# One feed-forward product scheme rearranged: running sums held in PSUM banks behind ScalarE copies, x rounded on ScalarE, sums and differences of h on VectorE

## What was changed

In the scheme of seven products, the running sums U1 and U2, which VectorE formed in SBUF from a bank and a tile, are now formed by TensorE: ScalarE copies a finished bank into the bank of the next product, and that product is accumulated on top of it. The order of the products and their banks change for this. Rounding x (`round_x`) goes from VectorE to ScalarE, in four chunks. The last sum of h and the splits of four blocks of h go from GpSimd to VectorE, and so do the additions that began x2; the blocks swap their halves of the queries (`queries_of`). The order of calls on VectorE and ScalarE changes: the first two additions of the outputs come ahead of the sums and splits of h, and on ScalarE the rounding of x takes the place of `bias_x1`, which moves behind `round_h(0)`.

```diff
--- before.py
+++ after.py
@@ -45,9 +45,12 @@
 
 
 
+
+
+
 W11, W12, W22, S1, S2, S3, S4 = range(7)
-PRODUCTS = [(W11, 0, 0, False), (S1, 1, 1, False), (S2, 2, 2, False), (S3, 3, 3, False),
-            (W12, 0, 0, True), (W22, 1, 3, True), (S4, 2, 1, True)]
+PRODUCTS = [(W11, 0, 0, False), (S1, 1, 1, False), (S2, 2, 2, True), (W12, 0, 0, True),
+            (S3, 3, 3, True), (S4, 2, 1, True), (W22, 1, 3, True)]
 
 
 PLACES = [0, 1, 3, 2, 0, 1, 2]
@@ -154,6 +157,9 @@
         def block_of(t, i, j):
             return t[:, 2 * i:2 * i + 2, HALVES[j]]
 
+        def queries_of(t, i, j):
+            return t[:, 2 * i:2 * i + 2, HALVES[1 - j]]
+
         def as_block(t):
             return t.rearrange("p (c q) -> p c q", c=2)
 
@@ -162,9 +168,8 @@
         w2_whole = [block_of(w2T, 0, 0), block_of(w2T, 1, 0), block_of(w2T, 1, 1)] + w2_sums
 
 
-        h_first, h_next = as_block(inv_sum[:, :]), block_of(hT, 0, 1)
-        h_whole = [block_of(hT, 0, 0), h_first, h_first, h_next, block_of(hT, 1, 0), block_of(hT, 0, 0), block_of(hT, 1, 1)]
-        u1, u2, u3 = as_block(probs[:, 2, :]), as_block(probs[:, 0, :]), as_block(probs[:, 1, :])
+        h_first, h_second, h_third = as_block(attnT[:, :]), as_block(inv_sum[:, :]), queries_of(hT, 0, 1)
+        h_whole = [queries_of(hT, 0, 0), h_first, h_second, h_third, queries_of(hT, 1, 0), queries_of(hT, 0, 0), queries_of(hT, 1, 1)]
 
 
         k_kept = nc.dram_tensor("k_kept", (BATCHES, 3, PROJ, KEYS), fp32, kind="Internal").ap()
@@ -190,10 +195,11 @@
 
 
         out_banks = [odds, late[1], late[0], odds]
-        wo_banks = [late[0], late[1], early[2], odds]
-
-
-        half_banks = [[late[0], evens, odds, late[1]], [early[2], early[0], early[3], early[1]]]
+        wo_banks = [early[2], early[3], late[1], odds]
+        down_banks = [early[0], early[1], late[1], late[0]]
+
+
+        half_banks = [[evens, odds, early[2], early[3]], [late[1], early[0], early[1], late[0]]]
 
 
         masks_loaded = sem("masks_loaded")
@@ -287,11 +293,9 @@
         h_late_split = sem("h_late_split")
         x1_biased = sem("x1_biased")
         corner_begun = sem("corner_begun")
+        side_begun = sem("side_begun")
         u1_copied = sem("u1_copied")
-        u2_done = sem("u2_done")
-        u3_done = sem("u3_done")
-        x2_begun = sem("x2_begun")
-        corner_done = sem("corner_done")
+        u2_copied = sem("u2_copied")
         down_mm = sem("down_mm")
         x2_done = sem("x2_done")
         late_score_mm = sem("late_score_mm")
@@ -510,35 +514,14 @@
 
             def split_x(n, p):
 
-                pool.wait_ge(x_rounded, n)
                 for c in range(CHUNKS):
+                    pool.wait_ge(x_rounded, CHUNKS * (n - 1) + c + 1)
                     nc.gpsimd.tensor_tensor(xT_lo[:, c, :], xT[p][:, c, :], xT_hi[:, c, :].bitcast(fp32), SUB).then_inc(x_split, 1)
                 pool.wait_ge(x_split, CHUNKS * n)
 
             def step(pair, p, has_late=True, has_early=True, first=False, has_next=True):
                 b = 2 * pair + p
                 a = b + 1
-
-                def split_late_h(n):
-
-                    place = PLACES[n]
-                    pool.wait_ge(h_rounded, 7 * b + n + 1)
-                    nc.gpsimd.tensor_tensor(as_block(hT_lo[:, place, :]), h_whole[n], as_block(hT_hi[:, place, :]).bitcast(fp32), SUB).then_inc(h_late_split, 1)
-
-                def sum_last_h():
-
-                    pool.wait_ge(h_summed, 3 * b + 3)
-                    pool.wait_ge(h_split, 3 * b + 1)
-                    nc.gpsimd.tensor_tensor(block_of(hT, 0, 0), block_of(hT, 1, 0), h_next, SUB).then_inc(h_last_summed, 1)
-
-                def begin_x2(n, i, j):
-                    if n == 0:
-                        pool.wait_ge(u2_done, b + 1)
-                    nc.gpsimd.tensor_tensor(block_of(x2T, i, j), u2, block_of(x1T, i, j), ADD).then_inc(x2_begun, 1)
-
-                def finish_corner():
-                    pool.wait_ge(u3_done, b + 1)
-                    nc.gpsimd.tensor_tensor(block_of(x2T, 1, 1), block_of(x2T, 1, 1), u3, ADD).then_inc(corner_done, 1)
 
                 if not has_late:
                     for c in range(CHUNKS):
@@ -565,16 +548,9 @@
                     for j in range(2):
                         nc.gpsimd.memset(v_home[3][j], 1.0).then_inc(group_ones_set, 1)
                 if has_late:
-                    split_late_h(2)
-                    sum_last_h()
                     pool.wait_ge(keys_rounded, b + 1)
                     nc.gpsimd.tensor_tensor(keys_lo[:, :], keys[p][:, :], keys_hi[:, :].bitcast(fp32), SUB).then_inc(keys_split, 1)
                     pool.wait_ge(keys_split, b + 1)
-                    for n in range(4, 7):
-                        split_late_h(n)
-                    begin_x2(0, 1, 0)
-                    begin_x2(1, 0, 1)
-                    finish_corner()
                 if has_early:
                     for c in range(CHUNKS):
                         pool.wait_ge(x1_rounded, CHUNKS * a + c + 1)
@@ -681,8 +657,22 @@
                     nc.scalar.copy(as_block(hT_hi[:, PLACES[n], :]), h_whole[n]).then_inc(h_rounded, 1)
 
                 def copy_u1():
+
                     act.wait_ge(down_mm, 7 * b + 1)
-                    nc.scalar.copy(u1, as_block(early[0][:, :])).then_inc(u1_copied, 1)
+                    nc.scalar.copy(down_banks[2][:, :], down_banks[0][:, :]).then_inc(u1_copied, 1)
+
+                def copy_u2():
+                    if has_next:
+                        act.wait_ge(q_rows_split, a + 1)
+                    if not first:
+                        act.wait_ge(out_done, CHUNKS * (b - 1) + 3)
+                    act.wait_ge(down_mm, 7 * b + 3)
+                    nc.scalar.copy(down_banks[3][:, :], down_banks[2][:, :]).then_inc(u2_copied, 1)
+
+                def round_x():
+                    act.wait_ge(x_loaded[p], 16 * (pair + 1 + p))
+                    for c in range(CHUNKS):
+                        nc.scalar.copy(xT_hi[:, c, :], xT[p][:, c, :]).then_inc(x_rounded, 1)
 
                 def bias_x1():
                     for c in range(CHUNKS):
@@ -770,14 +760,15 @@
                 relu(0)
                 if first:
                     round_w2(6)
-                bias_x1()
+                if has_next:
+                    round_x()
                 if not first:
                     round_late_probsT(b - 1)
                 if has_early:
                     copy_maxima()
                 relu(1)
                 round_h(0)
-                round_h(1)
+                bias_x1()
                 relu(2)
                 if has_early:
                     for i in range(4):
@@ -786,6 +777,7 @@
                 if has_early:
                     for i in range(4, HEADS):
                         exp(i)
+                round_h(1)
                 round_h(2)
                 if has_early:
                     part_evens()
@@ -796,8 +788,10 @@
                 if has_next:
                     round_q(a + 1, late[0])
                 copy_u1()
-                for n in range(4, 7):
-                    round_h(n)
+                round_h(4)
+                round_h(5)
+                copy_u2()
+                round_h(6)
                 if has_early:
                     round_attn(0)
                     round_attn(1)
@@ -866,7 +860,7 @@
                 def round_x():
 
                     dve.wait_ge(x_loaded[p], 16 * (pair + 1 + p))
-                    nc.vector.tensor_copy(xT_hi[:, :, :], xT[p][:, :, :]).then_inc(x_rounded, 1)
+                    nc.vector.tensor_copy(xT_hi[:, :, :], xT[p][:, :, :]).then_inc(x_rounded, CHUNKS)
 
                 def maxima(i):
                     t, half = i % TILES, i // TILES
@@ -883,20 +877,31 @@
 
                     if n == 0:
                         dve.wait_ge(h_done, CHUNKS * b + 2)
-                        nc.vector.tensor_tensor(h_first, h_next, block_of(hT, 0, 0), SUB).then_inc(h_summed, 1)
+                        nc.vector.tensor_tensor(h_first, h_third, queries_of(hT, 0, 0), SUB).then_inc(h_summed, 1)
                     elif n == 1:
                         dve.wait_ge(h_done, CHUNKS * b + CHUNKS)
-                        dve.wait_ge(h_split, 3 * b + 2)
-                        nc.vector.tensor_tensor(h_first, block_of(hT, 1, 1), h_next, SUB).then_inc(h_summed, 1)
+                        nc.vector.tensor_tensor(h_second, queries_of(hT, 1, 1), h_third, SUB).then_inc(h_summed, 1)
                     else:
                         dve.wait_ge(h_summed, 3 * b + 2)
-                        nc.vector.tensor_tensor(h_next, h_first, block_of(hT, 0, 0), ADD).then_inc(h_summed, 1)
+                        nc.vector.tensor_tensor(h_third, h_second, queries_of(hT, 0, 0), ADD).then_inc(h_summed, 1)
 
                 def split_h(n):
 
                     dve.wait_ge(h_rounded, 7 * b + n + 1)
                     place = PLACES[n]
```

(109 more changed lines are left out.)

## What the kernel has to compute

```python
Qh, Kh, Vh = heads(x @ W_q), heads(ctx @ W_k), heads(ctx @ W_v)
attn = softmax(einsum('bqhd,bkhd->bhqk', Qh, Kh) / 4)
X = x + einsum('bhqk,bkhd->bqhd', attn, Vh).reshape(b, 512, 128) @ W_o
h = relu(X @ w1.T + b1)
x2 = h @ w2.T + b2 + X
weights = softmax(x2 @ ctx^T)          # per batch, 512 x 120
out = x2 + weights @ ctx
```

## Where the time went without the edit

| | before |
|---|---|
| median of three runs | 763.26 us |
| the profiled execution | 756.29 us, its span 754.5 us |
| PE busy | 684.0 us (91%) |
| DVE busy | 543.8 us (72%) |
| ACT busy | 370.9 us (49%) |
| POOL busy | 400.8 us (53%) |
| mean granted TensorE clock | 0.986 of full speed |
| chain of waits, by engine | PE 51%, DVE 31%, issue 11%, ACT 2% |
| load of x (1 MB), issue to landing | 5.5 us, the median |
| ScalarE cast of 128x512, a block of h | 0.622 us |

### Profiler output for the unedited kernel

How to read it: one execution, slowest core, us unless ns; L and a number is a source line. 1 busy time by engine, 2 the same in 40 slices (tenths; PEclk the granted TensorE clock), 3 DMA queues, 4 the chain that set the end, 5 groups by cost and what they waited for, 6 DMA issues and landing times.

```text
span 754.5 us, 12660 instructions
## 1 busy us (share of the span) xinstructions
PE 684.0 (91%) x4236; PEld 566.2 (75%) x4236; DVE 543.8 (72%) x759; ACT 370.9 (49%) x755; POOL 400.8 (53%) x302
## 2 busy tenths in 40 slices
PE   6998989989899898989989898998989899899887
PEld 5885877859678685967868587786858778687877
DVE  5674966768697775868778586877859677786754
ACT  5645454453545535354553535445354544537351
POOL 3758755457364654736365474536637553561724
PEclk9999999999999999999999999999999999999999
DMA  9793424324262442425234142523415252341011
GB/s 327 236 272 118 114 71 149 100 76 103 97 150 69 132 115 72 107 97 150 69 123 123 57 121 97 146 74 118 119 53 136 84 151 82 106 89 57 12 58 56
DMA packets 43216, 84.71 MB, mean 112 GB/s; under 512 B 11345, under 2 KB 23073, under 8 KB 39577
## 3 DMA queue, kind: packets, MB, share of 16 engines
q1 hardware_dynamic: 42761, 83.64, 38.1%
q10 hardware_dynamic: 432, 0.77, 0.3%
HBM read 50.96 MB, written 33.18 MB: 112 GB/s over the span
## 4 chain that ended last, share of the span: by engine, by line
PE 51%; DVE 31%; issue 11%; ACT 2%; POOL 1%; DMA 1%; DVEq 1%; SPq 0%; POOLq 0%
PE late L1098 9%; PE late L1100 8%; PE late L1099 8%; PE evens L1306 7%; DVE hT_lo L899 6%; DVE swapped_sum L968 4%; DVE attnT_lo L983 4%; DVE x2T L987 4%; PE early L1189 3%; PE odds L1233 2%; PE evens L1233 2%; DVE inv_sum L972 2%; PE early L1290 2%; PE early L1212 1%; DVE probs L917 1%
## 5 line engine op out<-in xcount | busy, mean ns | idle before, releaser
L515 POOL TENSOR_TENSOR xT_lo<-xT,xT_hi 128x512 fp32r<-128x512 f32 x60 | 92.9, 1577 | 122.5 <-DVE xT_hi L869 122.5
L1098 PE MATMUL late<-x1T_hi,w1T_hi 128*128 128x512 f32 x256 | 107.4, 420 | 33.1 <-DVE x2T L987 32.9
L1290 PE MATMUL early<-hT_hi,w_hi 128*128 128x256 f32 x448 | 128.0, 286 | 7.9 <-DVE probs L922 6.1
L1290 PE MATMUL early<-hT_lo,w_hi 128*128 128x256 f32 x448 | 126.7, 283 | 0.0
L1290 PE MATMUL early<-hT_hi,w_lo 128*128 128x256 f32 x448 | 126.6, 283 | 0.0
L581 POOL TENSOR_TENSOR x1T_lo<-x1T,x1T_hi 128x512 fp32r<-128x512 f32 x64 | 79.7, 1280 | 46.2 <-ACT x1T_hi L741 46.2
L1100 PE MATMUL late<-x1T_hi,w1T_lo 128*128 128x512 f32 x256 | 103.4, 404 | 0.0
L1099 PE MATMUL late<-x1T_lo,w1T_hi 128*128 128x512 f32 x256 | 103.4, 404 | 0.0
L1290 PEld LDWEIGHTS early<-hT_hi,w_hi 128*128 128x128 f32 x448 | 85.7, 191 | 10.6 <-issue 7.8
L1098 PEld LDWEIGHTS late<-x1T_hi,w1T_hi 128*128 128x128 f32 x256 | 50.4, 197 | 49.3 <-DVE x2T L987 39.7
L1290 PEld LDWEIGHTS early<-hT_lo,w_hi 128*128 128x128 f32 x448 | 85.8, 192 | 0.6
(11 more groups left out here) (211 smaller groups left out, 1543.6 us busy)
## 6 DMA issues: line engine op xcount, KB each, us to landing
outT_dram<-x2T SPq DMA_DIRECT2D x64, 256.0 KB, 2.1
xT<-xT_dram SPq DMA_DIRECT2D x15, 1024.0 KB, 5.5
q_stack<-q_kept SPq DMA_DIRECT2D x30, 384.0 KB, 5.8
q_kept<-wo SPq DMA_DIRECT2D x30, 256.0 KB, 2.3
late_keysT<-ctxT_dram SPq DMA_DIRECT2D x17, 240.0 KB, 2.6
q_kept<-wq SPq DMA_DIRECT2D x15, 256.0 KB, 2.8
keys<-ctx_dram SPq DMA_DIRECT2D x16, 240.0 KB, 6.5
k_stack<-k_kept SPq DMA_DIRECT2D x30, 90.0 KB, 2.4
```

Of the source, the lines that this page charges most:

```text
L515: nc.gpsimd.tensor_tensor(xT_lo[:, c, :], xT[p][:, c, :], xT_hi[:, c, :].bitcast(fp32), SUB).then_inc(x_split, 1)
L1098: nc.tensor.matmul(out, w_hi, m_hi, start=first and n == 0, stop=False)
L1290: result = nc.tensor.matmul(out, w[:, factor, cols], h[:, place, rows], start=not adds and m == 0 and c == 0 and k == 0, stop=c == 1 and k ...
```

## Measured

New time over old: 0.9605, so faster.

The changed kernel takes 732.91 us, the median of four runs (732.1 to 735.2), against 763.73 us before: the ratio is 0.9605, 95% interval 0.9558 to 0.9652.

What follows compares the result with a forecast made beforehand. TensorE sets the time (91% busy), idling mostly at the fourth up-product and output projection. 1.9 us won minus 1.2 us lost gives 0.7 us in each of 14 steps, about 10 us: 753 us, range 737 to 774.

Steps and rivals of the forecast that it cites:

- First step: Fourth up-product: with the output additions first on VectorE, about 2.3 us of TensorE's 2.35 us wait per step go.
- Second step: ScalarE: rounding x waits for its load and holds ScalarE until about 463, delaying the exponentials; 1.9 us of gain are kept.
- Third step: Behind: new VectorE work ahead of the merge of the heads, last product waiting for x2; 1.2 us lost per step.
- Fourth step: VectorE: GpSimd's silence shortens splits, division and attention's split, about 3.5 us in all, against 3.4 us of added operations.
- The sum: Whole step: 1.9 - 1.2 = 0.7 us gained in each of 14 steps, about 10 us.
- the 0.4 us given back to ScalarE's exponentials: ScalarE: rounding x makes the exponentials later, so of about 2.3 us won in front 1.9 us are kept.
- the loss behind: Work ahead of the merge of the heads and the last product's wait for x2: 1.2 us lost per step.

## Review

### Why the prediction had the side right and the size wrong

**The main cause.** Before the change TensorE waited 2.35 us in every step, at the last of the four up-products (h = relu(X @ w1.T)), for the first two output additions (`out`), which stood on VectorE behind the rounding of x, a sum and two splits of h; after it the wait is gone (32.9 us in all became 0.8 us). What takes it away is the new order of the work around the output additions on VectorE and ScalarE together: the additions come first, and the rounding and the split of the first sum of h come last. The kernel before with this order, and a tile of its own for the second sum of h so that the split can wait, took 738.6 us against 763.0 us, a ratio of 0.9675 (0.9613 to 0.9738), where the whole change has 0.9605.

Parts of the order do not do it on the kernel before. With the additions moved on VectorE alone it took 754.6 us against 760.5 us, as TensorE then waited for the exponentials; with the rounding of the first sum of h put behind four exponentials too, 757.2 against 766.1 us, as TensorE then waited 2.1 us a step for the third addition. The changed kernel without the new place of that rounding on ScalarE took 802 us or more, as TensorE then waited for the exponentials (43.0 us in an execution of 815 us). The weightiest single piece is the late split of the first sum: the changed kernel with x rounded on VectorE again and x, a split and a sum back ahead of the additions, but this split still behind them, waited 0.8 us a step there and took 732.8 us, the time of the whole change. The late rounding and split alone, with all else as before, were not tried.

**First step: 2.3 us of wait go in front, as the additions come first. Right in size.** The stretch from the first four scores to the fourth up-product fell from 3.20 to 0.85 us, by 2.35 us. But the forecast put all of it down to the additions coming first; about 1.6 us of it go when only the split of the first sum of h moves behind them, in the changed kernel with x rounded on VectorE and a split and a sum still ahead.

**Second step: ScalarE gives part of it back, so that 1.9 us are left. Wrong in the steady loop.** The forecast had the rounding of x wait for its load and hold the exponentials, 0.4 us a step. It does wait, 2.17 us in the step shown, but in the steady loop TensorE never waits for exponentials: the change also moved the rounding of the first sum of h behind them, a line of the diff whose worth the forecast did not count. The load of x reaches TensorE another way, by the row of maxima, which ScalarE copies behind the rounding of x and which the scores need: 6.3 us of wait in the first step of the loop, which became 4.7 us longer, and 2.1 us in four later steps together.

**Third step: 1.2 us lost at the seven products and the output projection. Right in its sign, too large.** The seven products went from 11.26 to 12.07 us, the output projection from 2.86 to 2.75 us: 0.7 us lost. The last product waits 1.35 us a step for an addition of x2, a wait that the forecast named. The price of the moved work is more than this difference shows: with the four late splits and the last sum of h back on GpSimd the changed kernel took 717.7 us, 15 us less, with 10.96 us for the seven products. That part of the change alone costs half as much as the whole gains.

**Fourth step: a quieter GpSimd gives VectorE about 3.5 us a step. Too small in all, and wrong in whom it was due to.** The division went from 1004 to 425 ns and the split of the attention from 1207 to 417 ns, two of each a step; the split of the first sum went from 1685 to 685 ns and the two other splits that VectorE had before from 1416 to 655 ns: 2 x 0.58 + 2 x 0.79 + 1.0 + 2 x 0.76 = 5.3 us. With the late splits and the last sum back on GpSimd the division took 491 ns, the split of the attention 416 ns and the split of the first sum 685 ns, so it was hardly their leaving that paid. The splits in front are short because GpSimd's split of x now ends before them, at 452.22 us where the first of them starts at 452.89 us; the split of the attention because the additions for x2 have left GpSimd; the first division had run beside a late split of h, which in that kernel is nearly over when the division comes. The Trainium skill, "SBUF — State Buffer", section "Who interferes with whom", has a VectorE instruction with two SBUF inputs contend with a GpSimd instruction that reads SBUF, and one with at most one SBUF input, outside VectorE's 2-port modes, not. The trace agrees: the additions that read a bank stayed at 0.68 to 0.69 us throughout.

**What the sum left out: the clock.** Before the change the granted clock of TensorE was at half (1.2 of 2.4 GHz) six times between 60 and 700 us, for 3.4 us each, each time in or just ahead of the fourth up-product: once in the first step of the loop and five times at the wait of 2.35 us (busy us, matmuls, granted clock, DMA share and GB/s of single microseconds of the kernel before):

```profile
111.00:112.00 1.00, 0.00 (x0) 1.00 0.00 0
112.00:113.00 1.00, 0.24 (x1) 1.00 0.00 0
113.00:114.00 1.00, 1.00 (x4) 0.61 0.85 318
114.00:115.00 1.00, 1.00 (x4) 0.50 0.55 207
```

That is why the mean of the fourth up-product was 3.49 us where its median was 2.96 us. After the change it is 2.93 us, and from 100 to 700 us the clock is never below full. In other runs of the kernel before, 756 to 770 us, the mean clock is by and large lower where the time is longer: 0.984 at 756.1 us, 0.969 at 769.2 us; the runs of the changed kernel have 0.992 to 0.995. So in this loop the wait of 2.35 us cost about 0.5 us a step more than its length in the profiled execution (3.49 - 2.96), and the forecast priced it at its length and the clock at nothing.

**The sum, and what failed in it.** Forecast: 1.9 - 1.2 = 0.7 us a step, 10 us in all. Measured: 2.35 - 0.7 = 1.65 us in medians, and 2.29 us in means, 44.44 to 42.15 us, the rest being mostly the clock. So three terms failed, all to the same side: the 0.4 us given back to ScalarE's exponentials did not come (by the maxima 0.2 us a step came, in the mean), the loss behind was 0.7 and not 1.2 us, and the clock, 0.5 us, was left out. Thirteen steps give 29.8 us, less 4.7 us for the first step and 1.1 us at the end, with 0.2 us won ahead of it. The other 7 us between the two medians are there because the profiled execution of before, 756.3 us, was quicker than its median. The forecast was a small difference of two large terms, and the lower end of its range was only 26 us below the time before, less than the wait in front that the same page showed (32.9 us).

**What stays open.** With the new order alone the products wait 1.7 us a step for a running sum that VectorE forms; in the changed kernel that wait is absent and they take 12.07 instead of 12.60 us. Whether the copies into the banks or VectorE's shorter operations did this was not tried apart. Nor was the share of the clock measured by itself.

### What to carry to other kernels

When an engine in front waits for one operation, look at everything that stands ahead of it on the releasing engine, and then at what waits for the work that you push behind: here a move on VectorE alone only sent the wait on to ScalarE's exponentials. Work that is moved to a fuller engine is paid at the next place where that engine is last, even when each operation runs faster there. When two large terms nearly cancel in a forecast, the range has to be as wide as either of them.

### What the runs showed of the hardware

The length of a wait alone did not tell whether TensorE's clock fell to half. In the kernel before, the clock fell to half at five of the 14 waits of 2.35 us. With the additions moved on VectorE alone nearly every step has such a fall (mean clock 0.968), although its waits, 0.9 and 0.5 us in the step shown, are shorter than the one they replaced. And with the new order alone a wait of 1.7 us stands in every step, at the seven products, and the clock is 0.998 over the whole run.

A VectorE operation with two inputs in SBUF that began while GpSimd ran a 128x512 operation ended a fixed time after GpSimd's, by the trace. In the kernel before, between 100 and 680 us, all 26 divisions and all 26 splits of the attention (128x256) ended 0.28 to 0.29 us after it, whether they took 0.44 or 1.51 us, and all 13 splits of the first sum (128x512) 0.55 us after it. So what such a pair costs depends on where in GpSimd's operation VectorE begins.
